# Cross-attention with 6404 keys: left-over key pieces moved to the second pass, left rows added at chunk 46, first-pass projections respaced

## The edit

The six pieces move from pass 0, chunks 15 to 25, to pass 1, chunks 3 to 18, three chunks apart, and their exponential to chunk 17 of pass 1. The rows of the left-over keys are added at chunk 46 of a pass and no longer at chunk 40; those of pass 0 are added at chunk 23 of pass 1, and the turning, folding and inverting of its sums come 23 chunks later than in other passes. In pass 0 block b's keys are projected at chunk 4(b-1) and its values at 4(b-1)+2; before, the first of them were at chunks 0 and 1 and the others about two chunks earlier than now. The second half of the queries of pair 0 moves from chunk 7 to chunk 46.

```diff
-    LEFT_STEP, LEFT_EXP_STEP = 40, 27
-    LEFT_WORK = {15: "kl", 17: "vl", 19: "wt", 21: "gl", 23: "sl", 25: "vw"}
+    LEFT_WORK = {3: "kl", 6: "vl", 9: "wt", 12: "gl", 15: "sl", 18: "vw"}
+    LEFT_EXP_STEP, LEFT_FIRST_STEP, LEFT_STEP = 17, 23, 46
...
-        if t == 0 and c in LEFT_WORK:
+        if t == 1 and c in LEFT_WORK:
             return (LEFT_WORK[c], 0, 0)
         if h == 0:
-            if t == 0 and c in (0, 1, 7):
-                return {0: ("k", 0, 1), 1: ("v", 0, 1), 7: ("q", 0, 1)}[c]
-            at = c - 2 if t == 0 else c
-            if at >= 0 and at % 4 == 0 and at // 4 + 2 < BLOCKS:
-                return ("k", pair, at // 4 + 2)
-            if at >= 2 and at % 4 == 2 and at // 4 + 2 < BLOCKS:
-                return ("v", pair, at // 4 + 2)
+            if t == 0 and c in (44, 45, 46):
+                return {44: ("k", 0, BLOCKS - 1), 45: ("v", 0, BLOCKS - 1), 46: ("q", 0, 1)}[c]
+            b = c // 4 + (1 if t == 0 else 2)
+            if c % 4 == 0 and b < BLOCKS:
+                return ("k", pair, b)
+            if c % 4 == 2 and b < BLOCKS:
+                return ("v", pair, b)
...
-                if t == 0 and c == LEFT_EXP_STEP:
+                if t == 1 and c == LEFT_EXP_STEP:
...
-                    if t < PASSES - 1 and c == LEFT_STEP + AHEAD + 1:
+                    if 0 < t < PASSES - 1 and c == LEFT_STEP + AHEAD + 1:
...
-                dve.wait_ge(sums_done, FULL_CHUNKS * t + LEFT_STEP + AHEAD + 1)
+                dve.wait_ge(sums_done, FULL_CHUNKS if t == 0 else FULL_CHUNKS * t + LEFT_STEP + AHEAD + 1)
...
-                if t < PASSES - 1 and c == LEFT_STEP:
+                if t == 1 and c == LEFT_FIRST_STEP:
+                    add_left(0)
+                if 0 < t < PASSES - 1 and c == LEFT_STEP:
                     add_left(t)
...
-                if t > 0 and c == TURN_STEP:
+                behind = LEFT_FIRST_STEP if t == 1 else 0
+                if t > 0 and c == TURN_STEP + behind:
                     turn_sums(t - 1)
-                if t > 0 and c == FOLD_STEP:
+                if t > 0 and c == FOLD_STEP + behind:
                     fold_sums(t - 1)
-                if t > 0 and c == INV_STEP:
+                if t > 0 and c == INV_STEP + behind:
                     invert_rows(t - 1)
```

## The computation

```python
Q, K, V = split(x @ W_Q), split(ctx @ W_K), split(ctx @ W_V)
attn = softmax(Q @ K.T / sqrt(64))
out = merge(attn @ V) @ W_O + x
return (out - mean(out)) / sqrt(var(out) + 1e-5)
```

## Where the time went without the edit

| | |
|---|---|
| median of 3 runs | 1613.03 us (1612.73 to 1613.81) |
| profiled execution, its own time | 1613.7 us |
| span of the profile | 1611.8 us |
| TensorE (PE) busy | 1596.8 us (99%) |
| VectorE (DVE) busy | 1209.6 us (75%) |
| ScalarE (ACT) busy | 942.2 us (58%) |
| `add_left` (L856), 15 times | 18.2 us, 1212 ns each |

### Profiler output for the unedited kernel

The page is one execution under the profiler, slowest core; times in us unless marked ns, Lnnn a source line. Parts: engine busy times, 40 slices in busy tenths (PEclk is TensorE's granted clock), DMA queues, the critical chain, the costliest instruction groups (busy, mean ns, idle before and its releaser), DMA issues.

```text
span 1611.8 us, 39690 instructions
## 1 busy us (share of the span) xinstructions
PE 1596.8 (99%) x17468; PEld 647.6 (40%) x17468; DVE 1209.6 (75%) x1223; ACT 942.2 (58%) x1058; POOL 62.0 (4%) x42
## 2 busy tenths in 40 slices
PE   9999999999999999999999999999999999999998
PEld 4463344433443334433344333443334433344335
DVE  5678777787877878777777777878777787777876
ACT  5456565565656555656565656556565556655653
POOL 0001000010000000000000000000000000000100
PEclk9999999999999999999999999999999999999999
DMA  4000000000000000000000000000000000000000
GB/s 161 2 2 9 2 2 9 1 10 1 2 9 2 9 1 10 2 1 9 1 10 2 1 9 1 10 2 2 9 2 10 2 6 5 1 10 2 9 1 15
DMA packets 12991, 14.27 MB, mean 9 GB/s; under 512 B 4768, under 2 KB 8608, under 8 KB 12816
## 3 DMA queue, kind: packets, MB, share of 16 engines
q1 hardware_dynamic: 12528, 11.36, 2.3%
q10 hardware_dynamic: 288, 0.33, 0.1%
HBM read 10.60 MB, written 0.59 MB: 7 GB/s over the span
## 4 chain that ended last, share of the span: by engine, by line
PE 94%; DVE 4%; ACT 2%; issue 0%; ACTq 0%; DVEq 0%
PE o_ps L475 41%; PE s_ps L458 41%; PE w_ps L540 6%; PE w_ps L523 5%; DVE sums L849 2%; ACT probs L713 1%; DVE sums L856 1%; DVE v_all L835 0%; PE s_ps L617 0%; DVE k_all L835 0%; PE s_ps L597 0%; PE o_ps L617 0%; PE w_ps L555 0%; PE w_ps L588 0%; PE w_ps L617 0%
## 5 line engine op out<-in xcount | busy, mean ns | idle before, releaser
L849 DVE TENSOR_TENSOR sums<-sums,probs 128x1024 f32<-128x1024 f32 x785 | 979.4, 1248 | 362.1 <-ACT probs L713 356.2
L713 ACT ACTIVATE probs<-s_ps 128x1024 f32<-128x1024 f32 x801 | 819.7, 1023 | 635.3 <-PE s_ps L458 631.7
L475 PE MATMUL o_ps<-probs,v_all 64*64 64x512 f32 x6408 | 834.2, 589 | 0.0
L458 PE MATMUL s_ps<-q_sb,k_all 64*64 64x512 f32 x6408 | 834.2, 589 | 0.0
L458 PEld LDWEIGHTS s_ps<-q_sb,k_all 64*64 64x64 f32 x6408 | 250.1, 133 | 436.6 <-issue 427.4
L475 PEld LDWEIGHTS o_ps<-probs,v_all 64*64 64x64 f32 x6408 | 244.3, 133 | 376.2 <-issue 366.6
L523 PEld LDWEIGHTS w_ps<-wv_sb,ctx_all 64*64 64x64 f32 x3176 | 95.7, 133 | 61.6 <-issue 44.5
L523 PE MATMUL w_ps<-wv_sb,ctx_all 64*64 64x128 f32 x3176 | 106.2, 270 | 2.8 <-DVE k_all L835 2.8
L540 PE MATMUL w_ps<-ctx_all,wk_sb 64*64 64x512 f32 (+2 forms) x832 | 105.6, 575 | 0.7
L427 POOL TENSOR_TENSOR o_b<-o_a,o_b 128x512 f32<-128x512 f32 x15 | 31.8, 2121 | 1101.8 <-ACT o_a L773 1101.8
L835 DVE TENSOR_TENSOR k_all<-k_all,w_ps 128x512 f32<-128x512 f32 (+2 forms) x104 | 68.5, 658 | 1.0 <-ACT k_all L724 0.9
(11 more groups left out here) (100 smaller groups left out, 148.0 us busy)
## 6 DMA issues: line engine op xcount, KB each, us to landing
inv_sum<-inv_dram SPq DMA_DIRECT2D x30, 128.0 KB, 2.8
ctx_all<-in_ctxT SPq DMA_DIRECT2D x11, 256.0 KB, 6.0
quad_rows<-quad_sums SPq DMA_DIRECT2D x60, 4.0 KB, 1.8
x_sb<-in_x SPq DMA_DIRECT2D x1, 512.0 KB, 9.4
wo_sb<-in_wo SPq DMA_DIRECT2D x1, 512.0 KB, 10.8
out<-y SPq DMA_DIRECT2D x4, 128.0 KB, 1.8
left_rows<-p_left SPq DMA_DIRECT2D x30, 8.0 KB
inv_left<-inv_dram SPq DMA_DIRECT2D x30, 8.0 KB
```

The lines of the kernel that those rows point to most:

```text
L458: last = nc.tensor.matmul(s_ps[part(half), u % 2, head * QH:(head + 1) * QH], k_all[part(head), c * P + half * DH:c * P + (half + 1) * DH] ...
L475: last = nc.tensor.matmul(o_ps[part(head), rows, :], v_all[part(rows), c, part(head)], probs[part(rows), u % RING, head * QH:(head + 1) * QH],
L713: nc.scalar.activation(probs[:, u % RING, :], s_ps[:, u % 2, :], ACT.Exp, scale=SCALE).then_inc(probs_ready, 1)
L849: nc.vector.tensor_tensor(out=sums[0:rows, t % 2, :], in0=sums[0:rows, t % 2, :], in1=probs[0:rows, u % RING, :], op=ALU.add).then_inc(sum ...
```

## A guess before measuring

The prediction took TensorE to bound the kernel, with only its idle time to be won: 1613.0 less 4.7 early and 1.8 at the left rows, plus 0.7 of new waits, gave 1607.2 us, between 1605.0 and 1611.0.

## On the chip

Faster: a run takes 0.67% less time than it did.

The kernel takes 1602.43 us after the change (1602.04 to 1602.79, 6 runs) against 1613.24 us before (1612.73 to 1613.81, 6 runs): 10.8 us less, a ratio of 0.9933 with a 95% interval of 0.992 to 0.9945. The forecast was 1607.2 us, and its range ended at 1605.0. The granted TensorE clock is 0.999 of full speed in both profiles, the 2.4 GHz level, so it takes no part in the difference.

The account below looks back on a forecast made before the run.

Parts of the forecast that it names:

- TensorE as the bound, only its idle time to be won: Whole kernel: TensorE is busy for 1596.8 of 1611.8 us and no matmul goes, so only its idle time can be won.
- 4.7 us of losses in the first 80 us: From 10 to 80 us: TensorE idles 4.7 us as left-over pieces and block projections each wait for VectorE's addition.
- 1.8 us of losses at the left rows in later passes: Later passes' v projections near chunk 40: seven waits of about 0.26 us, 1.8 us together, would go.
- 0.7 us of new waits at the first key block and at chunks 44 to 46: Pass 0: piled-up k, v and q projections and the first key block were estimated to add 0.7 us of waits.
- Key blocks two chunks ahead of their scores come just in time: Pass 0: a chain of about 3.0 us fits within 3.5 us of TensorE work, so key blocks cause no wait.
- No harm from VectorE's lag at the turns of passes and in the second pass: Chunk 46 and pass 1's chunks 23 to 27: three 1.2 us VectorE operations fall into slack, with four ring buffers.
- The sum: Whole kernel: 1613.0 - 4.7 - 1.8 + 0.7 = 1607.2 us; faster by over 0.2% was given 0.80.

## Afterwards

### Why the prediction was wrong

**The main cause of the outcome.** TensorE no longer waits for VectorE to finish the projection piece ahead of the next one, in 23 places (8 early in the first pass and one near chunk 42 in each of 15 passes), and each such wait had cost about 0.23 us (0.2 to 0.3) more than the profile's idle time. By the chunk intervals (the distances between the starts of successive exponentials on ScalarE, one a chunk) these waits had cost 12.6 us; two waits that the change made cost 1.5. Moving the addition of the left rows from chunk 40 to 46 alone brought 6.2 us (1607.12 us), and so did leaving it at 40 and starting the next piece one chunk later (1607.02 us). Moving the left-over pieces to the second pass alone brought 5.2 us (1608.11 us). The whole change brought 10.8 us.

**TensorE as the bound, only its idle time to be won.** Right as to the engine. Wrong as to the measure: the shown idle time was taken for the whole cost of a wait. Groups of matmuls start 0.86 us apart but their rows are 1.04 us long. A wait first uses up that overlap of 0.18 us, which the row counts as busy, then shows idle time, and the group behind it takes some 0.05 us longer. This is the step that failed: the forecast counted 6.5 us for the waits to be removed, where the intervals show 12.6. It also accounts for most of the 5.3 us by which the busy time fell with the same matmuls.

**4.7 us of losses in the first 80 us.** Mechanism right, size off: the chunk intervals of the kernel before show 1.37 us lost at the second projection and 0.72 to 0.86 us at seven more pieces, 6.6 us in all.

**1.8 us of losses at the left rows in later passes.** Mechanism right, and the largest error of size: 0.41 to 0.50 us in seven even passes and 0.32 us in seven odd ones, 5.7 us. The odd ones were left out of the sum, as their shown idle time is below 0.1 us and the list of waits has no entry for them.

**0.7 us of new waits at the first key block and at chunks 44 to 46.** They are there, and were sized by idle time too: the rows show 0.28 and 0.66 us, the intervals lost 0.58 and 0.90, 1.5 us in all.

**Key blocks two chunks ahead of their scores come just in time.** Right for all but the first such block, which cost the 0.58 us named above: in the first pass TensorE shows no idle time between 20 and 100 us after the change. As idle time alone can hide a loss, the intervals decide: there they are the 1.72 us of a chunk without a piece or the 2.58 us of one with a piece, but for one pair of neighbours that is 0.30 us longer and 0.31 us shorter.

**No harm from VectorE's lag at the turns of passes and in the second pass.** Right: no interval there grew, beyond the left-over pieces' own matmuls (six pieces, 6.3 us).

**The sum.** With the measured sizes, and 0.3 us for the first pass's own addition, it is 1613.2 - 6.6 - 0.3 - 5.7 + 1.5 = 1602.1 us; 1602.43 was measured. What the respacing of the first pass brings by itself was not run. The intervals leave 0.6 us for it (11.1 less 4.8 for the pieces and 5.7 for the left rows in passes 1 to 14): of the 2.1 us of waits that it took away (1.37 and 0.72 us) the two that it made cost 1.5 again.

The Trainium skill says in Perfetto Trace Analysis, Tensor Engine Instruction (MATMUL, LD_WEIGHTS), that the profiler works out the end of a TensorE instruction instead of observing it. By that, idle time behind such an end is no measurement; the trace agrees, with 0.27 us of idle time where the starts show 0.50 lost. TensorE: Matmul & The Clock Gate, Step-by-step: what each phase is for, of the Trainium skill says that the drain of one matmul overlaps the fill of the next. The trace agrees in kind: the rows of neighbouring groups of eight overlap by 0.18 us, up to their modelled ends.

### What to carry to other kernels

On a pipelined engine that is nearly always busy, price a wait by the distance between starts of neighbouring groups, less the same distance where nothing waits, and look for waits that show no idle time at all: at the start of the last pass every kernel here loses 0.23 us by the exponentials, before the change with TensorE's rows end to end (the scores from 1501.68 us are 1.04 long, and the product starts at 1502.72). Compare rows of one length only, and hold the result against the pace of an engine that follows: where the rows before a wait were 1.19 us long and those behind it 1.04 (at the left rows of the first pass), the starts give 0.49 us and the exponentials 0.32. When several pieces share a buffer and each waits for the one before, a long operation of the finishing engine costs only what it delays the next piece: move the operation or the piece, either does. Here both brought 6.2 to 6.3 us.

### What was not expected of the hardware

The share of time in which weights are being loaded went from 40% to 66%, with the same 17468 loads. The two kernels that only lost the waits near chunk 42 have it too: with the left rows added at chunk 46 it is 67%, and with the next pieces one chunk later as well. The kernel with only the left-over pieces moved, which keeps those waits in passes 1 to 14, has 41%. The busy line with the left rows at 46:

```profile
PE 1592.4 (99%) x17468; PEld 1071.0 (67%) x17468; DVE 1209.8 (75%) x1223; ACT 941.2 (59%) x1058; POOL 62.1 (4%) x42
```

and with the pieces moved:

```profile
PE 1594.3 (99%) x17468; PEld 651.2 (41%) x17468; DVE 1209.2 (75%) x1223; ACT 943.2 (59%) x1058; POOL 61.9 (4%) x42
```

In the timelines the rows of eight matmuls are 1.04 to 1.07 us long in the one kind of stretch and 1.18 to 1.19 us in the other, but the groups start 0.86 us apart in both. So neither a longer row nor a higher share of weight loading made the chunk faster or slower.

The rows show when the form changes. TensorE before, around the last left-over piece and around the next wait:

```profile
76.85 1.04 PE L458 MATMUL s_ps<-q_sb,k_all 64*64 64x512 f32 x8
78.38 1.85 PE L588 MATMUL w_ps<-wo_sb,v_wide 64*64 64x128 f32 x57 [0.49 <-DVE v_all L835]
...
80.88 1.19 PE L458 MATMUL s_ps<-q_sb,k_all 64*64 64x512 f32 x8
...
115.27 1.19 PE L458 MATMUL s_ps<-q_sb,k_all 64*64 64x512 f32 x8
116.56 0.66 PE L540 MATMUL w_ps<-ctx_all,wk_sb 64*64 64x256 f32 x8
117.05 1.04 PE L475 MATMUL o_ps<-probs,v_all 64*64 64x512 f32 x8
```

In all six traces the long rows begin right behind the last left-over piece (at 157.7 us after the change). They end at the next wait of TensorE: at 117 us before, at 202 us with only the pieces moved. In the three kernels without the waits near chunk 42 they last to the start of the last pass (1491 to 1496 us) and end at the wait there. Why that piece starts the long form and a wait ends it is not settled by these runs.

The Trainium skill, Perfetto Trace Analysis, Identifying the Most-Contended Engine, recommends the busy share of weight loads, beside the share of the peak in matmul work, as a measure of TensorE's headroom. Here the measurement differs for the first of the two: 41% and 67% belong to kernels of 1608.1 and 1607.1 us.
